# How many row-score pieces run beside heads 8 to 13, and where the negated maxima of heads 10 to 12 are turned

## What was changed

The table now names heads 8 to 13 as well. Beside heads 8 and 9 stand 14 and 12 pieces (16 and 16 before), beside heads 10 and 11 stand 17 each and beside 12 and 13 stand 18 each (16 before): 96 as before. The turn of head 10's maxima moves beside head 9 from tile 2 to 3; those of heads 11 and 12 move beside heads 10 and 11 from tile 4 to 6. All else is as it was, and no instruction is added or removed.

```diff
-    EARLY = ((2, 2, 2, 2, 1, 1, 1, 1), (2, 2, 2, 2, 1, 2, 2, 1), (2, 2, 2, 1, 2, 2, 2, 1))
-    EARLY_MAX_AT = (4, 4, 3)
+    PIECES_BESIDE = {
+        0: (2, 2, 2, 2, 1, 1, 1, 1), 1: (2, 2, 2, 2, 1, 2, 2, 1), 2: (2, 2, 2, 1, 2, 2, 2, 1),
+        FIRST_R - 2: (2, 2, 2, 2, 1, 1, 2, 2), FIRST_R - 1: (2, 2, 2, 1, 1, 1, 2, 1),
+        FIRST_R: (3, 2, 2, 2, 2, 2, 2, 2), FIRST_R + 1: (3, 2, 2, 2, 2, 2, 2, 2),
+        FIRST_R + 2: (3, 2, 2, 2, 3, 2, 2, 2), FIRST_R + 3: (3, 2, 2, 2, 3, 2, 2, 2)}
+    MAX_BESIDE = {0: 4, 1: 4, 2: 3, FIRST_R - 1: 3, FIRST_R: 6, FIRST_R + 1: 6}
...
-        return EARLY_MAX_AT[n] if n < len(EARLY) else LATE_MAX_AT if is_relative(n) else MAX_AT
+        return MAX_BESIDE.get(n, LATE_MAX_AT if is_relative(n) else MAX_AT)
...
-        counts = EARLY[n] if n < len(EARLY) else share(n + 2) if n + 2 < HEADS else [0] * NS
+        counts = PIECES_BESIDE.get(n, share(n + 2) if n + 2 < HEADS else [0] * NS)
```

More of the change, by code:

```diff
@@ L400, in stage_attention @@
             a_order += row
-        if n + 1 >= len(EARLY):
+        if n + 1 not in PIECES_BESIDE and n >= 2:
             assert not to_come or to_come[0] == ("piece", n + 3, 0)
```

## The program it belongs to

```
# relative attention: the whole row, with an embedding of the distance clipped to 32
rel_idx = jnp.clip(pos[None, :] - pos[:, None], -MAX_REL, MAX_REL) + MAX_REL
scores = jnp.einsum('bihd,bjhd->bhij', Q, K) * inv_sqrt_dk
scores = scores + jnp.einsum('bihd,ijd->bhij', Q, rel_k_emb[rel_idx]) * inv_sqrt_dk
attn = jax.nn.softmax(scores, axis=-1)
ctx = jnp.einsum('bhij,bjhd->bihd', attn, V) + jnp.einsum('bhij,ijd->bihd', attn, rel_v_emb[rel_idx])

# causal attention: keys up to the query
att = jnp.where(causal, jnp.einsum('bhqd,bhkd->bhqk', q, k) / jnp.sqrt(hd), -jnp.inf)
y = jnp.einsum('bhqk,bhkd->bhqd', jax.nn.softmax(att, axis=-1), v)
```

## The kernel as it stood

| what | value |
| --- | --- |
| median of 3 runs | 626.51 us (625.1 to 639.92) |
| the profiled execution | 624.48 us |
| its span on the slowest core (core 3) | 622.8 us; the eight cores 618.2 to 622.8 |
| busy on core 3 | PE 584.1, DVE 492.2, ACT 435.9, POOL 252.3 us |
| mean granted TensorE clock | 0.992 on core 3, 0.992 to 0.997 over the cores |

### Profiler output for the unedited kernel

One profiled execution on the slowest core, in us unless ns is written; L12 is line 12 of the kernel. 1 busy time (PEld: TensorE's weight loads), 2 busy tenths in 40 slices (PEclk: granted clock), 3 DMA queues, 4 the chain that ended last, 5 costly groups with the idle time before them and its releaser, 6 DMA issues. The chain is left out here.

```text
span 622.8 us, 14700 instructions; the slowest of 8 cores (618.2 to 622.8 us)
## 1 busy us (share of the span) xinstructions
PE 584.1 (94%) x5522; PEld 362.6 (58%) x5522; DVE 492.2 (79%) x1508; ACT 435.9 (70%) x728; POOL 252.3 (41%) x259
## 2 busy tenths in 40 slices
PE   5899999999999999999999999979998999889996
PEld 2455555445555555555555554467686787468794
DVE  6568888998888888988886577667789999887563
ACT  3865666458787788787878865747978788576613
POOL 4143467930666766556640002360139633110000
PEclk9999999999999999999999998979999999999999
DMA  5313556212444334544432237730192401000000
GB/s 143 119 35 112 199 186 179 79 30 72 130 149 148 122 122 124 152 152 130 134 106 66 65 92 151 136 101 2 28 320 67 136 34 35 1 2 1 2 1 10
DMA packets 66736, 60.26 MB, mean 97 GB/s; under 512 B 20786, under 2 KB 56393, under 8 KB 66537
## 3 DMA queue, kind: packets, MB, share of 16 engines
q1 hardware_dynamic: 66665, 59.32, 32.6%
HBM read 37.40 MB, written 21.46 MB: 95 GB/s over the span
## 5 line engine op out<-in xcount | busy, mean ns | idle before, releaser
L872 ACT ACTIVATE h_probs<-h_b_ps 128x1024 f32<-128x1024 f32 (+7 forms) x256 | 210.9, 838 | 100.5 <-PE h_b_ps L1099 57.0
L1070 PE MATMUL h_a_ps<-ks,q 96*128 96x512 bf16 (+3 forms) x544 | 158.3, 327 | 2.2 <-DVE h_part_max L919 0.9
L919 DVE TENSOR_REDUCE h_part_max<-h_a_ps 128x1 f32<-128x512 f32 (+4 forms) x320 | 151.5, 501 | 7.9 <-PE h_a_ps L1070 7.9
L899 DVE TENSOR_REDUCE h_part_max<-h_a_ps 128x1 f32<-128x512 f32 (+1 forms) x192 | 101.5, 553 | 40.6 <-PE h_a_ps L1070 20.3
L1168 PE MATMUL h_o_ps<-h_probs,vs 128*32 128x256 f32 (+7 forms) x1280 | 112.6, 311 | 0.3
L1108 PE MATMUL h_b_ps<-q,ks 99*128 99x128 bf16 (+2 forms) x448 | 89.8, 287 | 0.0
L1070 PEld LDWEIGHTS h_a_ps<-ks,q 96*128 96x128 bf16 x544 | 47.7, 97 | 67.8 <-DVE h_part_max L919 30.9
L913 DVE CUSTOM_DVE_ANT_0 h_near<-h_a_ps,rel_rows 128x160 f32<-128x160 f32 (+2 forms) x160 | 48.8, 305 | 17.8 <-PE h_a_ps L1070 17.7
L1661 DVE TENSOR_TENSOR e_mid_pair<-e_mid,e_mid_pair 128x512 fp32r<-128x512 f32 x64 | 55.6, 914 | 6.0 <-ACT e_mid_pair L1546 5.4
L1168 PEld LDWEIGHTS h_o_ps<-h_probs,vs 128*32 128x32 f32 x1280 | 46.5, 109 | 20.7 <-ACT h_probs L872 8.4
L1097 PE MATMUL h_b_ps<-q,ks 99*128 99x512 bf16 (+1 forms) x192 | 52.7, 332 | 4.5 <-DMA q<-h_neg_maxT 3.4
(11 more groups left out here) (347 smaller groups left out, 1056.0 us busy)
## 6 DMA issues: line engine op xcount, KB each, us to landing
rel_rows<-rel SPq DMA_DIRECT2D x16, 768.0 KB, 4.8
window<-h_win SPq DMA_DIRECT2D x16, 768.0 KB, 3.6
rel<-by_distance SPq DMA_DIRECT2D x8, 520.0 KB, 4.8
e_w<-in_exp_w SPq DMA_DIRECT2D x16, 256.0 KB, 4.1
by_distance<-gates SPq DMA_DIRECT2D x8, 512.0 KB, 4.3
by_distance<-window SPq DMA_DIRECT2D x8, 504.0 KB, 6.0
by_distance<-in_mats SPq DMA_DIRECT2D x1, 2647.5 KB, 14.3
split<-h_win SPq DMA_DIRECT2D x3, 768.0 KB, 4.5
```

The source lines that it names most:

```text
L872: nc.scalar.activation(probs[:, j, lo:S], b_ps[j % 2][:, lo:S], ACT.Exp).then_inc(exp_done, 1)
L899: last = nc.vector.tensor_reduce(parts[:, hf:hf + 1], ps[:, 0:hi - lo], AX.X, ALU.max)
L919: last = nc.vector.tensor_reduce(parts[:, part:part + 1], ps[:, a - lo:b - lo], AX.X, ALU.max)
L1070: last = nc.tensor.matmul(ps[:, a - lo:b - lo], lhs, ks[0:AROWS, u, kind, a:b], start=(m == 0), stop=False, skip_group_check=True)
```

## Timing with the edit

Run time went up by 1.5%.

The changed kernel takes 634.09 us (median, 633.74 to 636.35) against 626.23 us for the kernel before measured beside it: a ratio of 1.0148 (95% interval [1.0128, 1.0168], as in all brackets behind a ratio below), so 9.3 us longer. The forecast was 632.0, with a range from 626.5 to 637.0. The profiled execution has a span of 632.2 us on its slowest core, core 5 (626.1 to 632.2 over the cores), 9.4 us above the span before. In some runs part of the cores have a lower clock for long and the time is some per cent longer; such runs are in the medians and left out of the ratios, so the two don't always fit.

The account below looks back on a forecast made before the run. DVE was taken to set the pace in heads 8 and 9, PE from head 10 on. Terms -3.9 + 1.6 + 6.0 + 3.2 = +6.9 us on 624.48 gave 631.4, plus 0.6: 632.0 us, range 626.5 to 637.0.

Parts of the forecast that it names:

- Heads 8 and 9: Fewer pieces there relieve DVE until SP's issue of the maxima limits: -3.9 us, bounds 2.7 to 4.4 gained.
- Head 10's turn a tile later: Beside head 9: moving this turn costs nothing, because SP is not through with its loads by then.
- Heads 10 to 13: Six pieces come back where PE sets the pace: +1.6 us, 0.2 of it for three pieces filling three banks.
- My own mark for it: Sign of error: heads 12 and 13 growing by over a microsecond each without a wait for the DMA.
- The two waits: Ahead of heads 11 and 12 PE waits 2.91 to 3.15 us each for the maxima: +6.0 us, bounds 5.2 to 7.0.
- The clock: Behind each new wait, at heads 11 and 12, one clock fall of 1.61 us: +3.2 us, bounds 0 to 6.4.
- The first rival: At heads 11 and 12 the move pays and the waits do not come: -2.3 us, 622.8 us, chance 0.12.
- The second: Rival: waits come at heads 11 and 12 but the clock stays: +3.7 us, 628.8 us, chance 0.22.
- The third: Rival: the clock stays down through heads 11 and 12, 13.1 us in place of 3.2: 641.9 us, chance 0.04.
- term 1: The forecast gain in heads 8 and 9 from relieving DVE of pieces: -3.9 us, bounds 2.7 to 4.4.

Follow-up runs that it names:

- the kernel with the fill: Changed kernel plus 12 matmuls, results unread, ahead of the first matmul of heads 11 and 12: 628.92 us, ratio 1.0082 to the kernel before.
- the kernel that was timed again: Changed kernel with turns at tile 4 and one extra piece beside each of heads 10 to 15, at tile 1: ratio 0.9973 to the kernel before.

## Looking back

### Why the prediction was right, term by term

The sum was right in its sign and 2.4 us too low (6.9 for 9.3), and each of the four terms came from the cause that I had named; what I had wrong is what limits heads 8 and 9 next, and why head 10's turn is free. From one head's start to another's, with the idle times and the kernel whose wait is filled to separate them, the terms measure -3.14 + 2.66 + 5.62 + 4.37 = +9.51 us (they are taken by subtraction, so they add up); predicted were -3.9 + 1.6 + 6.0 + 3.2.

- **Heads 8 and 9: -3.1, forecast -3.9 (within its bounds).** DVE was what held them, but it isn't any longer: at 131.01 it stands idle 0.37 us for PE, while before it ended 1.77 us behind head 10's start. The limit that I took for the next one, SP's issue 7.06 us after the head's start plus the landing, gives 9.1 us a head; the heads take 9.54 and 9.86, with DVE busy 9.28 and 9.42 and PE 9.22 and 9.28, and heads 9 and 10 start without a wait for the DMA, so it isn't SP that limits them. My reading, argued from these busy times and not shown, is that two engines that are each nearly full and wait for each other in turn come before SP. No experiment took this apart, since all kernels but the one with the turns alone have the same lines for heads 8 and 9.
- **Head 10's turn a tile later: free, but not for the reason given.** I had said that SP wouldn't be through with its loads by then. It was: they were done at 129.46, and SP waited for the copy of the later turn, which itself waited 0.36 us for DVE. So the issue comes 7.55 us after head 9's start in place of 7.06. It costs nothing only because the issue is still 2.31 us ahead of head 10, 0.3 more than the landing took at heads 11 and 12.
- **Heads 10 to 13: +2.7, forecast +1.6 (bounds 1.0 to 4.1).** This is the step that was mis-sized most in proportion. My own mark for it, over a microsecond in each of heads 12 and 13, was reached by head 13 and nearly by head 12: they grew by 1.06 and 0.94 us (14.75 in the kernel with the fill) without a wait for the DMA. Of head 13's 1.06, two pieces by 0.23 are 0.46, PE's idle time is 0.35 (14.88 - 14.53, such as the 0.21 us for DVE's `h_part_max` in the kernel with the turns at 4), and 0.25 lie inside PE's busy time, where I can't split them. I had put 0.2 on all four heads for this. With the turns at tile 4 the place decides what the same six pieces cost: 2.8 us with the third pieces at even tiles, 1.94 in the put-off rows of odd tiles, 2.1 one to a head.
- **The two waits: 5.6, forecast 6.0.** 2.80 and 2.82 in place of 2.91 to 3.15: the landing took 1.99 us, a little under the shortest that I had. Together with the clock behind them they decide: the turns alone give 1.0142, the pieces alone 0.9996.
- **The clock: 4.4, forecast 3.2 (bounds 0 to 6.4).** It fell behind both waits, on all eight cores. One fall of 3.4 us costs 1.5 us here, close to the 1.61 forecast; but on core 5, and on five more, one of the two lasted 6.8 us and cost 2.85. The bound of 6.4 allowed for that, the value taken didn't. The evidence for a fall behind each wait was thinner than I told it: in the kernel before, five cores waited 1.31 to 1.44 us at the start of head 29, and only core 3 shows a fall. The Trainium skill (TensorE: Matmul & The Clock Gate, section on HAM oscillation) describes a matmul loop that pays anew for each of its waits for a DMA, some 3 to 5 us long there. The 16 waits of the changed kernel, 2.79 to 2.83 us, are a little shorter and were paid anew all the same; of the five waits of 1.31 to 1.44 in the kernel before only one was.

The first rival, that the waits don't come, fell with 2.80 and 2.82 us. The second, that the clock stays, fell with the two stretches at 0.50. With PE kept at work, which gives the clock of that rival, the change costs 5.1 us by its ratio of 1.0082 where the rival had 3.7 (that the 628.92 us of that run lie near the rival's 628.8 is luck: the kernel before took 624.15 beside the one and 626.23 beside the change). The third fell with 1.00 behind 173.40: the clock comes back inside the head. One sum of the range was wrong: term 1 at 2.7 and one fall more make 634.8, not 637; with both falls twice as long it is 636.4. The measured time lies under both.

### What to carry to other kernels

Before moving the last step of a hand-over later, look at what its engine does between it and the wait: here 2.4 us of matmuls behind the turn (tile 5) left 0.7 us of idle time, none (tile 6) left 2.8, and the clock then added 80% more. When one engine is relieved, ask which engines beside it are nearly full before counting on the next single limit: 4.1 us taken off DVE gave 3.1. Where the work goes to a bound engine, try its place before its number: six pieces cost 2.8 or 1.94 us by place alone. If a wait of several microseconds on PE can't be had shorter, filling it with matmuls whose results nobody reads kept the clock here and gave back 4 of 9 us.

### What the runs showed of the hardware

Behind a wait of 2.8 us the clock fell nearly always here, but not every time. It did in 16 of 16 cases in the changed kernel, in 15 of 16 with the turns alone and in 30 of 32 with four of them. The exception with the turns alone, core 0, in PE's timeline (the starts of heads 11 and 12) and the stretches around the first:

```profile
150.67 0.33 PE L1117 MATMUL h_b_ps<-ident,rel_rows 128*128 128x128 f32 x1 [2.84 <-DMA q<-h_neg_maxT]
...
167.41 0.47 PE L1117 MATMUL h_b_ps<-ident,rel_rows 128*128 128x128 f32 x1 [2.87 <-DMA q<-h_neg_maxT]
```

```profile
143.00:150.67 7.67, 4.83 (x54) 2.48 (x47) 4.81 (x18) 4.92 (x8) 0.00 (x0) 1.00 0.01 3
150.67:154.00 3.33, 3.33 (x37) 2.04 (x38) 2.19 (x9) 1.71 (x4) 0.83 (x3) 1.00 0.00 0
```

The same wait on this core as on the others, and 1.00 before and behind it. Without the fall head 11 takes 16.74 us here, 2.73 less than on core 6 with the same waits at both its ends (19.47) and a mean clock of 0.84: the price of the clock once more, with no instruction added. Of the shorter waits, 1.43 us was followed by a fall and 1.37 was not the earlier trace rows, nor were three more of 1.31 to 1.44 in the kernel before, such as this one on core 6:

```profile
384.62 0.60 PE L1097 MATMUL h_b_ps<-q,ks 99*128 99x512 bf16 x2 [1.44 <-DMA q<-h_neg_maxT]
```

```profile
384.62:388.00 3.38, 3.38 (x46) 2.04 (x50) 2.19 (x9) 2.69 (x4) 0.00 (x0) 1.00 1.21 231
```

At the same place in the kernel that was timed again two of three waits of 1.40 us were followed by a fall. Behind 0.69 and 0.79 none was seen on any core. Behind the waits of 2.8 us a fall lasted 3.4 or 6.8 us, nothing between. What decides which length comes, and which wait escapes, stays open: the same instructions stand ahead of it on all cores, and no run varied the moment of the wait by itself.
